# Row maxima of two attention layers: by DMA into one row of the moving operand

### What is the reference?

```python
scores = q @ k.T * scale                      # per head, 512 x 512
scores = where(causal, scores, min)
attn   = softmax(scores)                      # exp(s - max over keys) / sum
out    = attn @ v
x      = x + layernorm(out @ o_w.T)           # x = x + layernorm(...) four times over
```

### What was edited?

`mcol` no longer goes through TensorE and VectorE. When its maxima are there, SyncE issues a DMA from `mcol[:, q, :]` (128 partitions x 32 bytes) into a single partition of `mrow`, as 4096 consecutive bytes, query by head. The slots of `mrow` therefore change from head by query to query by head; the score matmuls read them with a step of 8 elements (32 bytes) between columns, and GpSimd's copy of the queries is written with the same step. Two semaphores `m_moved` count the DMAs; SyncE and GpSimd wait until the slot's last readers are done, and VectorE waits for the DMA before it overwrites `mcol`. The step topT leaves the ring `misc`. The semaphores of the layer norms are shared by all layers.

```diff
-        mrow = m.sb("mrow", [P, 2, HPAIR, P], F32R)
+        mrow = m.sb("mrow", [P, 2, P, HPAIR], F32R)
-        MROW = slice(0, HPAIR) if latent else slice(HD, HD + HPAIR)
-        LOWK = HD + HPAIR
+        MROW = 0 if latent else HD
+        LOWK = HD + 1
...
+        def moves(s, p, q):
+            return 16 * ((s * NPAIR + p) * 2 + q // 2 + 1)
+        def rows_read(engine, b, p, q):
+            p, q = (p, q - 2) if q >= 2 else ((p if p else NPAIR) - 1, q + 2)
+            engine.wait_ge(score_ready, b * NU + (p * TT * (TT + 1) + (q + 1) * (q + 2)))
...
 (GpSimd, layer 0)
-                        pool.wait_ge(misc_ready, item("m", i) + 1)
+                        tops = [n for k, a, n in steps if k == "top" and a[:2] == (p, q)]
+                        if steps is not prologue:
+                            rows_read(pool, b, p, q)
+                        pool.wait_ge(top_ready, item("top", tops[-1]) + 1)
                         pool.sem_inc(passed, 1)
-                        nc.gpsimd.tensor_copy(mrow[0:HD, q % 2, :, :],
+                        nc.gpsimd.tensor_copy(mrow[0:HD, q % 2, :, :].rearrange("p n h -> p h n"),
                                               qa[0:HD, p % 2, :, q * P:(q + 1) * P]).then_inc(q_moved, 1)
...
 (VectorE)
                     if kind == "top":
                         p, q, heads = args
+                        if heads[0] == 0 and steps is not prologue and not (steps is opening and p == 0 and q >= 2):
+                            dve.wait_ge(m_moved[q % 2], moves(nx if p == 0 and q < 2 else b, p - 1, q))
...
-                    if kind == "topT":
-                        p, q = args
-                        if steps is prologue:
-                            dve.wait_ge(set_up, 3)
-                        dve.wait_ge(misc_ready, item("m", i) + 1)
-                        nc.vector.tensor_tensor(mrow[MROW, q % 2, :, :],
...
-                                                ALU.mult).then_inc(misc_free, 1)
...
 (TensorE)
-                    if kind == "topT":
-                        p, q = args
-                        pe.wait_ge(top_free, item("top", last(steps, s, "top", p, q)) + 3)
-                        nc.tensor.transpose(bank[0:HPAIR, 0:P], mcol[:, q, :], ident[:]).then_inc(misc_ready, 1)
...
                         if g == 0 and k == 0:
-                            pe.wait_ge(misc_free, item("m", last(steps, s, "topT", p, q)) + 3)
+                            pe.wait_ge(m_moved[q % 2], moves(b, p, q))
...
-                        shift = mrow[:, q % 2, g * HG:(g + 1) * HG, :]
+                        shift = mrow[:, q % 2, :, g * HG:(g + 1) * HG].rearrange("p n h -> p h n")
...
 (SyncE)
+                    if kind == "topT":
+                        p, q = args
+                        if steps is not prologue:
+                            rows_read(sp, b, p, q)
+                            sp.sem_inc(passed, 1)
+                        elif latent:
+                            sp.wait_ge(set_up, 3)
+                        sp.wait_ge(top_free, item("top", last_item(steps, s, "top", p, q)) + 3)
+                        sp.dma_start(mrow[MROW:MROW + 1, q % 2, :, :].bitcast(F32).rearrange("p n h -> p (n h)"),
+                                     mcol[:, q, :]).then_inc(m_moved[q % 2], 16)
```

More of the change, by code:

```diff
@@ L81, with __init__ @@
 class Norm:
-    def __init__(self, m, const, which):
+    def __init__(self, m, const, which, before):
+        self.before = before
         self.stats = m.sb(f"{which}_stats", [P, TT, 6])
@@ L90, in __init__ @@
         self.minus_half = const["minus_half"]
-        self.linked = m.sem(f"{which}_ln_linked")
-        self.var_ready = m.sem(f"{which}_ln_var_ready")
-        self.rstd_ready = m.sem(f"{which}_ln_rstd_ready")
+        self.linked, self.var_ready, self.rstd_sem = const["norm_sems"][which]
     def statistics(self, nc, dve, tiles, count):
+        count = count + self.before
         for j, tile in enumerate(tiles):
@@ L108, in power, with rstd_ready @@
     def power(self, nc, pool, count):
-        pool.wait_ge(self.var_ready, count + 1)
+        pool.wait_ge(self.var_ready, count + self.before + 1)
         nc.gpsimd.tensor_tensor(self.rstd[:], self.var[:], self.minus_half[:, 0:TT],
-                                ALU.pow).then_inc(self.rstd_ready, 1)
+                                ALU.pow).then_inc(self.rstd_sem, 1)
+    def rstd_ready(self, dve, count):
+        dve.wait_ge(self.rstd_sem, count + self.before + 1)
     def apply(self, nc, out, tile, j):
@@ L338, in feed_forward_steps, with feed_forward @@
     return prologue, opening, body, final, counts[0], counts[1]
-def feed_forward(nc, tag, x, const, weights, hidden, moe=None, out=None):
+def feed_forward(nc, tag, x, const, weights, hidden, before_this, moe=None, out=None):
     NT = -(-hidden // P)
@@ L353, in feed_forward @@
         m = Names(nc, ctx, tag)
-        norm = Norm(m, const, "in")
-        norm_y = Norm(m, const, "out")
+        norm = Norm(m, const, "in", before_this)
+        norm_y = Norm(m, const, "out", before_this)
         ident = const["ident"]
@@ L537, in section @@
                     if kind == "norm":
-                        dve.wait_ge(norm.rstd_ready, n + 1)
+                        norm.rstd_ready(dve, n)
                         for j, tile in enumerate(x_of(n)):
@@ L613, in section @@
                     if kind == "residual":
-                        dve.wait_ge(norm_y.rstd_ready, b + 1)
+                        norm_y.rstd_ready(dve, b)
                         for j in range(TT):
@@ L768, in attention_steps @@
     steps = []
-    count = {"m": 0, "top": 0, "unit": 0, "evac": 0, "rope": 0, "high": 0, "wquery": 0, "topT": 0}
+    count = {"m": 0, "top": 0, "unit": 0, "evac": 0, "rope": 0, "high": 0, "wquery": 0}
     def add(kind, *args, ring=None):
@@ L777, in add @@
         count["high"] += kind in HIGH
-        count["topT"] += kind == "topT"
     def rope(kind, *args):
@@ L803, in topT @@
     def topT(p, q):
-        return [lambda: add("topT", p, q, ring="m")]
+        return [lambda: add("topT", p, q)]
     def output(p):
@@ L832, in late @@
         maxima = tops(0, 0) + topT(0, 0), tops(0, 1) + topT(0, 1)
-        if (count["m"] + (2 if latent else TT + 2)) % 2:
+        if (count["m"] + (0 if latent else TT)) % 2:
             add("even", ring="m")
@@ L970, in attention @@
         m = Names(nc, ctx, tag)
-        norm = Norm(m, const, "in")
-        norm_y = Norm(m, const, "out")
+        norm = Norm(m, const, "in", w["before"])
+        norm_y = Norm(m, const, "out", w["before"])
         ident = const["ident"]
@@ L1038, in attention @@
             q_moved = m.sem("q_moved")
+        m_moved = [m.sem(f"m_moved{i}") for i in range(2)]
         xn_ready = m.sem("xn_ready")
@@ L1240, in section @@
                         xb = tiles_of(nx)
-                        dve.wait_ge(norm.rstd_ready, nx + 1)
+                        norm.rstd_ready(dve, nx)
                         for j in range(TT):
@@ L1386, in section @@
                         done = b - args[0]
-                        dve.wait_ge(norm_y.rstd_ready, done + 1)
+                        norm_y.rstd_ready(dve, done)
                         for j in range(TT):
@@ L1405, in section @@
                 for s, (kind, args, i) in enumerate(steps):
-                    if kind in ("xT", "key", "value", "keyT", "query", "queryT", "topT", "oproj", "yT", "even", "hold"):
+                    if kind in ("xT", "key", "value", "keyT", "query", "queryT", "oproj", "yT", "even", "hold"):
                         pe.wait_ge(misc_free, item("m", i) + 1)
@@ L1476, in section @@
                         ins.then_inc(top_ready, 1)
-                    if kind == "topT":
-                        p, q = args
-                        pe.wait_ge(top_free, item("top", last(steps, s, "top", p, q)) + 3)
-                        nc.tensor.transpose(bank[0:HPAIR, 0:P], mcol[:, q, :], ident[:]).then_inc(misc_ready, 1)
                     if kind == "even":
-                        nc.tensor.transpose(bank[0:HPAIR, 0:P], mcol[:, 0, :], ident[:]).then_inc(misc_ready, 1)
+                        nc.tensor.transpose(bank[0:HPAIR, 0:P], ident[:, 0:HPAIR], ident[:]).then_inc(misc_ready, 1)
                     if kind == "unit":
@@ L1553, in section @@
             def section(steps, item, b, nx):
-                for kind, args, i in steps:
+                for s, (kind, args, i) in enumerate(steps):
+                    if kind == "topT":
[8 more added lines that the diff above has]
+                                     mcol[:, q, :]).then_inc(m_moved[q % 2], 16)
                     if kind == "wquery" and not (steps is final and args[0] == NPAIR - 1):
@@ L1636, in attention0 @@
                       loads=[(x[:, 0:TT, :], a["x"][:, 0:TT, :])])
-        w = dict(const, latent=False, x=a["x"], rslots=1, scale=1.0 / 8.0, query=a["a0_query"], key=key, out=a["a0_out"],
```

(9 more changed lines are left out.)

### Where does the old version spend its time?

One profiled execution on the slowest core, in us unless ns is written; L12 is line 12 of the kernel. 1 busy time (PEld: TensorE's weight loads), 2 busy tenths in 40 slices (PEclk: granted clock), 3 DMA queues, 4 the chain that ended last, 5 costly groups with the idle time before them and its releaser, 6 DMA issues. The chain is left out here.

```text
span 2356.2 us, 28481 instructions
## 1 busy us (share of the span) xinstructions
PE 1962.7 (83%) x8647; PEld 1403.0 (60%) x8647; DVE 1387.6 (59%) x2677; ACT 1113.1 (47%) x2101; POOL 904.6 (38%) x750
## 2 busy tenths in 40 slices
PE   3798889898888889896588997589899898995797
PEld 2565656565566556563466775467676566662576
DVE  4566756766676656762556554365557566553465
ACT  2377656666567656673332221136355354462322
POOL 2376536665466546562000000135345344442000
PEclk7799989999999899998799999589999999997899
DMA  2001001100101010011200000100000000000100
GB/s 87 19 20 42 29 31 38 37 29 28 38 33 42 24 37 32 28 33 50 83 27 1 1 0 29 81 1 6 14 20 19 6 14 19 19 14 25 54 19 18
DMA packets 36188, 67.58 MB, mean 29 GB/s; under 512 B 12496, under 2 KB 14672, under 8 KB 35664
## 3 DMA queue, kind: packets, MB, share of 16 engines
q1 hardware_dynamic: 36048, 65.90, 8.6%
HBM read 62.99 MB, written 2.88 MB: 28 GB/s over the span
## 5 line engine op out<-in xcount | busy, mean ns | idle before, releaser
L1137 POOL TENSOR_TENSOR a_probs_l<-a_probs,a_probs_h 128x512 fp32r<-128x512 f32 x480 | 634.7, 1325 | 728.7 <-PE a_pv L1518 539.3
L1197 ACT ACTIVATE a_probs_h<-a_score 128x512 fp32r<-128x512 f32 x480 | 287.7, 599 | 292.9 <-PE a_score L1505 286.0
L1336 DVE TENSOR_REDUCE a_mcol<-a_top 128x1 f32<-128x512 f32 (+3 forms) x528 | 319.5, 638 | 121.1 <-PE a_top L1474 107.9
L1472 PE MATMUL a_top<-a_keyh,a_qa 128*128 128x128 f32 (+3 forms) x768 | 271.5, 422 | 53.2 <-DVE a_mcol L1336 42.5
L1199 ACT ACTIVATE a_probs<-a_score 128x512 f32<-128x512 f32 x480 | 285.2, 594 | 18.3 <-POOL a_probs_l L1137 18.0
L1518 PE MATMUL a_pv<-a_probs_h,a_Vh 128*128 128x512 f32 x480 | 229.3, 478 | 4.5 <-POOL a_probs_l L1137 4.3
L1208 ACT ACTIVATE a_drow<-a_pv 1x512 f32<-1x512 f32 x192 | 113.2, 590 | 226.4 <-PE a_pv L1518 223.8
L1505 PE MATMUL a_score<-a_qa,a_keyh 128*128 128x512 f32 x480 | 197.9, 412 | 12.9 <-ACT a_probs L1199 8.5
L1472 PEld LDWEIGHTS a_top<-a_keyh,a_qa 128*128 128x128 f32 x768 | 159.5, 210 | 81.5 <-DVE a_mcol L1336 57.6
L1518 PE MATMUL a_pv<-a_probs_h,a_Vl 128*128 128x512 f32 x480 | 194.1, 404 | 0.0
L1518 PE MATMUL a_pv<-a_probs_l,a_Vh 128*128 128x512 f32 x480 | 193.0, 402 | 0.0
(11 more groups left out here) (215 smaller groups left out, 4212.1 us busy)
## 6 DMA issues: line engine op xcount, KB each, us to landing
a_rtile<-a_recips SPq DMA_DIRECT2D x176, 128.0 KB, 2.9
a_wo<-in_a_out SPq DMA_DIRECT2D x17, 512.0 KB, 3.3
f_stage<-in_f_weights SPq DMA_DIRECT2D x22, 384.0 KB, 3.3
a_wq_raw<-in_a_query SPq DMA_DIRECT2D x16, 512.0 KB, 3.3
a_rowsums<-a_drow SPq DMA_DIRECT2D x192, 2.0 KB
a_rot<-a_recips SPq DMA_DIRECT2D x16, 128.0 KB, 2.9
a_w_factor<-in_a_nope SPq DMA_DIRECT2D x1, 2048.0 KB, 8.3
a_w_factor<-in_a_wo SPq DMA_DIRECT2D x1, 2048.0 KB, 14.5
```

The costliest lines, as they stand in the source:

```text
L1137: nc.gpsimd.tensor_tensor(probs_l[:, i % 2, :], probs[:, i % WHOLE, :], probs_h[:, i % 3, :].bitcast(F32), ALU.subtract).then_inc(lows_rea ...
L1197: nc.scalar.activation(probs_h[:, i % 3, :], score[i % 2][:], ACT.Exp, scale=scale)
L1336: nc.vector.tensor_reduce(mcol[:, q, heads[0]:heads[-1] + 1], v, AX.X, ALU.max).then_inc(top_free, 1)
L1472: nc.tensor.matmul(topb[i % 2][:, c * n:(c + 1) * n], qa[:, p % 2, h, q * P:(q + 1) * P], kh, start=True, stop=False)
```

### How long did it take before?

| | |
|---|---|
| median of 3 runs | 2363.05 us |
| profiled execution: own time / span | 2358.11 us / 2356.2 us |
| granted TensorE clock, mean over the span | 0.919 |
| busy over the span: PE, PEld, DVE, ACT, POOL | 1962.7, 1403.0, 1387.6, 1113.1, 904.6 us |
| attention of layer 0 (60 to 1320 us): PE, DVE, POOL busy | 1061.10, 794.54, 601.14 us |
| attention of layer 1 (1500 to 2160 us): PE, DVE, POOL busy | 577.08, 375.65, 273.52 us |
| VectorE's one-hot product (L1344) | 96 times, 116.5 us, 1214 ns each |
| GpSimd's copy of the queries into a_mrow (L1118) | 64 times, median 1034 ns |
| PE idle until VectorE's maxima, before the maxima's scores (L1472) | 42.5 us, 45 times |
| DMAs of 16 KB: a_recips<-a_dcol, a_dcol<-a_rowsums | 1.4 and 1.7 us from issue to landing |

### What was predicted before the run?

It took TensorE as the bound, busy 1638 of 1920 us in the attention stages. Terms -43 + 5 + 70 gave +32 us, so 2393 us; it predicted 2390 us, range 2322 to 2430.

### What happened to the run time?

New time over old: 1.0114, so slower.

The changed kernel took 2390.53 us (median of 4 runs, 2387.35 to 2394.07) against 2363.01 us before: ratio 1.0114, 95% interval 1.0088 to 1.014. It is slower by 27.5 us. The profiled execution took 2394.07 us, its span is 2392.3 us and its mean granted clock 0.924.

A forecast was written before the change was run, and what follows sets the result against it.

The forecast's parts named there:

- The read's price: Score matmuls reading mrow with a 32-byte step: two column times per column, about 0.23 us more each, 480 times, 110 us.
- What of it reaches the end: Of the 110 us added on TensorE, its idle time and overlapping waits take perhaps a third, leaving 70 us.
- The removals: Attention stages: 96 transposes (13 us on TensorE), VectorE's 96 products (116.5 us there) and waits hung on them go; together -43 us.
- the 30 us of waits: TensorE's waits for maxima (22.6 us) and behind a_mrow (15.9 us): part returns in other lines, 30 us counted as saved.
- The DMA's latency: 96 small DMAs on SyncE's queue, placed about 5 us ahead of use, mostly hide; 5 us allowed at eight sequence changes.
- GpSimd's copy: GpSimd's copy of the queries, written with the same step, may slow too, off the path; no time counted.
- The sum: Whole kernel: -43 for removals, +5 for DMA waits, +70 for the stepped read, giving +32 us, so 2393 us.
- the price of the layout: Query-by-head mrow: 70 us, all from TensorE's stepped read after absorption, nothing for GpSimd's stepped copy.

### Why was the prediction right, and which of its terms were not?

**Main cause.** The kernel became 27.5 us slower because the row maxima, to come as one consecutive DMA, had to lie query by head, and the score matmuls then read their moving operand with 32 bytes between columns. Each of the 480 such matmuls took about 592 ns instead of 396 by its record, 94 us more work for an engine that was already busy 85% of these stages. With that read alone made consecutive, and the DMA kept, the kernel took 2345.8 us: 45 us less than the changed kernel and 18 less than the one before. With the layout alone put into the kernel before, where VectorE's product then writes with the same step too, it took 2443.0 us, 79 more than before. The prediction forecast a slower kernel for this reason, at odds that were close to even (0.52 slower, 0.42 faster).

**The read's price.** The prediction had no row for such a read, and supposed two column times per column, 0.23 us more for each matmul and 110 us for all. The traces show 0.196 us by the records, and by the starts 0.42 us to the next one instead of 0.23, so 0.19. The mechanism held; the price was 94 us, 15% under the forecast. The Trainium skill, "SBUF — State Buffer", section "Specifications (TRN2)", says in its row on cachelines that full bandwidth needs at least two hits in each 16-byte line. This case agrees: with one float32 taken from each line, 512 columns took 0.42 us instead of 0.23. Steps between 4 and 32 bytes were not run.

**What of it reaches the end.** The prediction let a third be absorbed and counted 70 us. Measured: 45 us with GpSimd's copy slow (2390.5 against 2345.8), and 18.6 us with the copy consecutive (2370.7 against 2352.1). This term was over-sized. Two things took up the rest. First, TensorE's idle time: with the slow copy, it fell in the profile of layer 0 from 127.5 us with the consecutive read to 102.9 with the stepped one, which takes up 25 of 60 us of added busy time. Second, the granted clock was higher with the stepped read: medians over all runs of 0.926 against 0.9205 with the slow copy, and 0.930 against 0.9155 with the consecutive one. Over 1960 us of TensorE's busy time that is worth about 12 and 31 us, as an estimate. Why the clock differs was not tried.

**The removals.** The prediction counted -43 us for transposes, VectorE's product and the waits at them, and 5 us of new DMA waits, together -38. With read and write both consecutive the kernel was 11.7 us faster than before (ratio 0.9948, 0.9929 to 0.9968), so less than a third of this came. The step that failed is the 30 us of waits: taking away the transposes took away 38.5 us of waits with their names, but TensorE's waits for VectorE's maxima before the next maxima's scores rose from 42.5 to 52.3 us, and those for VectorE's low parts of the queries from 12.7 to 27.1. Over the score stretches of both layers TensorE's idle time was 166 us instead of 169. Those two waits are for VectorE's own work, which did not change: its 528 reductions to maxima took 319.5 us before and 319.6 with the DMA, and its 64 subtractions that write those low parts 44.5 us in both. What was taken off VectorE became idle time of VectorE, which before those reductions waited 168.7 us for TensorE instead of 107.9. In these profiles layer 0 became 17 us longer and layer 1 21 us shorter. The granted clock was lower in three tenths of layer 0 (0.91 to 0.93 instead of 0.97), but with the read alone consecutive it was not lower there, and layer 0 was still 13 us longer than before. Why layer 0 became longer stays open.

**The DMA's latency.** It was taken as mostly hidden, with 5 us of waits at the changes of sequence. It landed in 1.9 us, and TensorE waited for it 2.9 us in all in the changed kernel. Right.

**GpSimd's copy.** The prediction said that it may slow too, "off the path", and counted nothing for it. That step was wrong. Its time doubled, 1034 to 2157 ns, and with the copy alone made consecutive the kernel took 2370.7 us, 20 less, where TensorE's waits for it were only 7.0 us. The difference lies in layer 0, where TensorE did the same work in 23 us less at a granted clock of 0.96 instead of 0.94. When the read was consecutive too, making the copy consecutive gained nothing (2352.1 against 2345.8 us). So the two costs don't add, and the trace doesn't settle how the copy acts.

**The sum.** The forecast of +32 us came close to the measured 27.5 by luck: the removals were over-counted by about 26 us and the price of the layout (70 forecast, 38.4 measured for read and write together) by about 32, and the two errors cancel. The recorded sum also has a slip: 2363 + 32 is 2395, not 2393. The agreement says that the sign and the mechanism of the loss were right, not that the terms were.

### What carries over to other kernels?

Before laying out a tile for the convenience of the DMA that fills it, count its readers: here 96 small DMAs were made simple, and 480 matmuls on the bounding engine paid 0.2 us each. Taking work off a second engine gained little here, as the bounding engine's waits moved to the next line; price such a removal by the waits that will come next, not by those that vanish. Where a layout is in doubt, a kernel that reads the same bytes consecutively, in the wrong order, prices it in one run; run it with the other costs both present and absent, since here the same read was worth 45 us in one case and 19 in the other. A DMA that writes the maxima head by query, so that all readers stay consecutive, was not tried.

### What did the runs show that was not expected?

- One and the same step of 32 bytes costs a factor of 1.8 as a write by VectorE (1215 to 2143 ns for 8x1024), of 2.1 as a write by GpSimd (1034 to 2157 ns for 64x1024), and of 1.8 as a read by TensorE (0.23 to 0.42 us for 512 columns).
- A transfer of 128 partitions x 32 bytes into one partition landed in 1.9 us, with 525 ns of issue on SyncE; TensorE waited 2.9 us in all for 96 of them.
- A shorter instruction on GpSimd went with 23 us less busy time on TensorE for the same instructions, beside a granted clock of 0.96 instead of 0.94 in that stage.
- Of two kernels that differ in the read alone, the one with the slow read had the higher granted clock over all its runs (0.926 against 0.9205, and 0.930 against 0.9155), and gave back part of what the read cost.
